# The products behind a cross-attention walk: whole float32 operands against high and low halves in three passes

## The edit

The weights of the 31 products (three for query, key and value, twelve of the SwiGLU block, sixteen of the experts) become 31 groups of 1 MB, 512 inputs by 512 outputs each. Seven groups are loaded during the walk; the others stream through a ring of eleven slots, each loaded when the group eleven places before it has been used. ScalarE copies each group's weights to a high half in fp32r, into a ring of eight; the low half is written over the raw weights, by GpSimd alone for the first seven groups and by GpSimd and VectorE, half each, for the others. Activations are split too: ScalarE copies the turned rows to a high half, VectorE subtracts the low half, where before VectorE copied them whole. TensorE makes three passes a group in fp32r: high activations by high weights, high by low, low by high. The output product keeps whole operands. The router's product is split as well, and stands inside the first expert group. The diff, cut to its core (transfers, splits, products):

```diff
+GK, GQ, GV = 0, 1, 2
+GG, GU, GD = (3, 5, 7, 10), (4, 6, 8, 11), (9, 12, 13, 14)
+GF_, GP = (15, 16, 17, 19, 21, 23, 25, 27), (18, 20, 22, 24, 26, 28, 29, 30)
+NG = 31
+NG_EARLY = 7
+RAWS, HIS = 11, 8
+EARLY = NG_EARLY * KC * D
...
+POOL_PIECES = [(g, h) for g in range(NG_EARLY) for h in range(2)] + [(g, 1) for g in range(NG_EARLY, NG)]
+EXPERT_HIGH = [(23,), (24,), (25, 26), (27,), (28, 29), (30,), (), ()]
+POOL_LN3 = POOL_PIECES.index((17, 1))
+DVE_PIECES = [(g, 0) for g in range(NG_EARLY, NG)]
...
+        def raw(g):
+            r = g % RAWS
+            if r < NG_EARLY:
+                return early[:, r * KC * D:(r + 1) * KC * D].rearrange("p (k n) -> p k n", k=KC)
+            return raw_x[r - NG_EARLY][:, :, :]
+        def low(g):
+            return w_lo[g % RAWS]
...
+        def low_half(eng, g, h):
+            eng.wait_ge(w_hi_ready, 2 * g + h + 1)
+            ks = slice(2 * h, 2 * h + 2)
+            return eng.tensor_tensor(low(g)[:, ks, :], raw(g)[:, ks, :], w_hi[g % HIS][:, ks, :].bitcast(f32),
+                                     ALU.subtract)
...
+            def load_group(g):
+                sp.dma_start(raw(g).rearrange("p (h k) n -> p h (k n)", h=2),
+                             stream_in[2 * g:2 * g + 2, :, :].rearrange("h p f -> p h f")).then_inc(slot_loaded[g % RAWS], 16)
+            sp.wait_ge(v_done, NT)
+            sp.dma_start(w_o[:, :, :], wo_in).then_inc(wo_loaded, 16)
+            sp.wait_ge(f_done, JOBS * NT)
+            load_group(7)
+            load_group(8)
...
-            sp.dma_start(w_o[:, :, :], wo_in).then_inc(wo_loaded, 16)
-            sp.dma_start(swi_b[:, :], swib_in).then_inc(swib_loaded, 16)
-            sp.dma_start(w_out[:, :, :], wout_in).then_inc(wout_loaded, 16)
-            sp.dma_start(fc0[:, :, :], fc_in[0, :, :, :]).then_inc(fc0_loaded, 16)
...
+            load_group(9)
+            load_group(10)
+            for g in range(RAWS, NG):
+                sp.wait_ge(group_used, g - RAWS + 1)
+                load_group(g)
...
+            def low_pieces(a, b):
+                for g, h in POOL_PIECES[a:b]:
+                    low_half(pool, g, h).then_inc(w_lo_pool, 1)
+            pool.wait_ge(kf_lo_ready, NT + 1)
+            low_pieces(0, 2)
...
+            low_pieces(2, 6)
             rstd(2, 8, 2)
             for i in range(2):
+                low_pieces(6 + i, 7 + i)
...
+            low_pieces(8, POOL_LN3)
             rstd(3, 8, 1)
+            low_pieces(POOL_LN3, len(POOL_PIECES))
...
+            def weight_high(g):
+                wait_loaded(act, g)
+                if g >= HIS:
+                    act.wait_ge(group_used, g - HIS + 1)
+                for h in range(2):
+                    weight_half(g, h)
+            def weight_half(g, h):
+                ks = slice(2 * h, 2 * h + 2)
+                act.activation(w_hi[g % HIS][:, ks, :], raw(g)[:, ks, :], ACT.Copy).then_inc(w_hi_ready, 1)
...
+            act.wait_ge(v_done, TILES * LAST)
+            weight_half(0, 0)
+            tile_last(NT - 1, 1)
+            weight_half(0, 1)
             for b in range(2):
                 features_high_last(b)
+            weight_half(1, 0)
...
+            weight_half(1, 1)
...
+            act.wait_ge(f_done, JOBS * NT)
+            for g in (2, 3, 4):
+                weight_high(g)
+            act.wait_ge(kv_done, NT + 1)
+            for g in (5, 6):
+                weight_high(g)
...
+            def turned_high(n):
+                for b in range(2):
+                    act.wait_ge(actT_done, 2 * n - 1 + b)
+                    act.activation(act_hi[:, 2 * b:2 * b + 2, :], turn_ps[b][:, 0:2 * P].rearrange("p (k t) -> p k t", k=2),
+                                   ACT.Copy).then_inc(act_hi_ready, 1)
+            def hidden_high(n):
+                act.wait_ge(hidT_done, n + 1)
+                act.activation(hid_hi[n % 2][:, :, :], f_ps[n % 2][:, :].rearrange("p (k t) -> p k t", k=KC), ACT.Copy)\
+                   .then_inc(hidT_hi_ready, 1)
...
+            act.wait_ge(tail_small_loaded, 16 * 4)
+            act.activation(wr_hi[:, :, :], w_router[:, :, :], ACT.Copy).then_inc(wr_hi_ready, 1)
+            weight_high(7)
+            act.wait_ge(group_used, GK + 1)
...
+            weight_high(8)
...
             act.activation(eq[:, :], k_ps[0], ACT.Sigmoid, scale=stat[:, 11:12]).then_inc(gateq_ready, 1)
-            for n in range(DFF // D):
-                act.wait_ge(g_done, n + 1)
+            weight_high(9)
...
+            nd = DFF // D
+            for n in range(nd):
+                act.wait_ge(group_used, GG[n] + 1)
                 if n >= 2:
                     act.wait_ge(hid_ready, n - 1)
                 act.activation(gate[:, n % 2, :], k_ps[n % 2], ACT.Sigmoid).then_inc(gateg_ready, 1)
+                if n == 0:
+                    weight_high(11)
+                    weight_high(12)
+                if n == 1:
+                    weight_high(13)
+                    hidden_high(0)
+                    weight_high(14)
+                if n == 2:
+                    weight_high(15)
+                    hidden_high(1)
+                    weight_high(16)
+                    weight_high(17)
+                if n == 3:
+                    weight_high(18)
+                    hidden_high(2)
+                    weight_high(19)
+                    weight_high(20)
+                    hidden_high(3)
+            weight_high(21)
+            weight_high(22)
+            turned_high(4)
...
+            for n in range(2 * nd):
+                expert_high(n)
+                if n >= 1:
+                    hidden_high(nd + n - 1)
+                for g in EXPERT_HIGH[n]:
+                    weight_high(g)
+            hidden_high(3 * nd - 1)
...
+            def wait_low(g, h):
+                if (g, h) in DVE_PIECES:
+                    pe.wait_ge(w_lo_dve, DVE_PIECES.index((g, h)) + 1)
+                else:
+                    pe.wait_ge(w_lo_pool, POOL_PIECES.index((g, h)) + 1)
...
+            def hi_hi(g, ps, x, cols, start, turned=0):
+                pe.wait_ge(w_hi_ready, 2 * g + 2)
                 for k in range(KC):
                     if turned and k % 2 == 0:
+                        pe.wait_ge(act_hi_ready, 2 * (turned - 2) + 1 + k // 2)
+                    pe.matmul(ps, x[:, k, :], w_hi[g % HIS][:, k, cols], start=start and k == 0, stop=False)
+            def hi_lo(g, ps, x, cols):
+                for k in range(KC):
+                    if k % 2 == 0:
+                        wait_low(g, k // 2)
+                    pe.matmul(ps, x[:, k, :], low(g)[:, k, cols], start=False, stop=False)
...
+            def lo_hi(g, ps, x, cols, stop, turned=0):
+                for k in range(KC):
+                    if turned and k % 2 == 0:
                         pe.wait_ge(actT_ready, 2 * turned - 1 + k // 2)
-                    last = pe.matmul(ps, act_t[:, k, :], w[:, k, at:at + n], start=start and k == 0,
-                                     stop=stop and k == KC - 1)
+                    last = pe.matmul(ps, x[:, k, :], w_hi[g % HIS][:, k, cols], start=False, stop=stop and k == KC - 1)
                 return last
+            full = slice(0, D)
+            def group(g, ps, turned=0):
+                hi_hi(g, ps, act_hi, full, True, turned)
+                hi_lo(g, ps, act_hi, full)
+                lo_hi(g, ps, act_lo, full, True, turned).then_inc(group_used, 1)
...
-            pe.wait_ge(early_loaded, 16 * NPIECE)
-            rows(k_ps[1], act_T, w_qkv, D, turned=2).then_inc(qkv_done, 1)
+            group(GK, k_ps[1], 2)
+            group(GQ, k_ps[0])
...
-            rows(v_ps[0], act_T, w_qkv, 2 * D).then_inc(qkv_done, 1)
+            pe.wait_ge(expk_ready, 1)
+            pe.matmul(f_ps[0][:, :], tri[:, :], wexp, start=True, stop=True).then_inc(cum_done, 1)
+            group(GV, v_ps[0])
...
-            def hidden_down(n, w, at, first, last_one):
...
+                x_hi, x_lo = hid_hi[n % 2], hid_lo[n % 2]
+                pe.wait_ge(hidT_hi_ready, n + 1)
+                for b in range(2) if last_one else (0,):
+                    ps, cols = (half_ps[b], slice(b * D // 2, (b + 1) * D // 2)) if last_one else (down_ps, full)
+                    hi_hi(g, ps, x_hi, cols, first or last_one)
+                    hi_lo(g, ps, x_hi, cols)
+                    pe.wait_ge(hidT_ready, n + 1)
+                    last = lo_hi(g, ps, x_lo, cols, before_last or last_one)
+                    if last_one and b == 0:
+                        last.then_inc(half_done, 1)
+                last.then_inc(group_used, 1)
...
+                    group(GG[n], k_ps[n % 2], 0 if n else 3)
+                    group(GU[n], v_ps[n % 2])
...
-                    hidden_down(n - 2, w_out, (n - 2) * KC, n == 2, n == nd + 1)
+                    hidden_down(n - 2, GD[n - 2], n == 2, n == nd, n == nd + 1)
...
```

(217 more changed lines are left out.)

48 lines of the change are left out of this document (12 added, 36 removed).

## The computation

```python
# cross-attention with linear features, 16 heads: the long walk over the context
q, k, v = heads(ln(x), Wq, bq), heads(ctx, Wk, bk), heads(ctx, Wv, bv)
qp, kp = relu(q @ Wqf.T), relu(k @ Wkf.T) * mask
x = x + ((qp @ (kp.T @ v)) / (qp @ kp.sum(0) + 1e-8)) @ Wo.T + bo
# gated causal attention and SwiGLU
z = ln(x)
q, k, v = split(rms(z) @ w_qkv.T, 3)              # w_qkv 1536 x 512
w = exp(rms(k))
y = sigmoid(rms(q)) * (cumsum(w * v) / (cumsum(w) + 1e-6))
u, g = split(y @ w_swiglu.T, 2)                   # w_swiglu 4096 x 512
x = x + z + (u * silu(g)) @ w_out.T               # w_out 512 x 2048
# two experts, the better one of each row
z = ln(x)
logits = z @ w_router.T                           # w_router 2 x 512
h = z @ w_fc[e].T                                 # w_fc 2 x 2048 x 512
a = where(h >= 0, h, 0.5 * h) ** 2
x = x + pick(a @ w_proj[e].T, argmax(logits)) * softmax(logits).max()
```

## Baseline

| | |
|---|---|
| median of three runs | 890.89 us |
| profiled execution: time, span | 890.36 us, 888.5 us |
| busy: TensorE, its weight load | 876.2 us (99%), 727.3 us (82%) |
| busy: VectorE, ScalarE, GpSimd | 617.1 us (69%), 509.8 us (57%), 362.8 us (41%) |
| granted TensorE clock | 1.0 |
| TensorE busy in 779.93 to 823.07 us (SwiGLU block) | 43.14 us of 43.14 |
| TensorE busy in 827.25 to 888.50 us (experts) | 58.71 us of 61.25 |

### One profiled run, no edit

How to read it: one execution, slowest core, us unless ns; L and a number is a source line. 1 busy time by engine, 2 the same in 40 slices (tenths; PEclk the granted TensorE clock), 3 DMA queues, 4 the chain that set the end, 5 groups by cost and what they waited for, 6 DMA issues and landing times.

```text
span 888.5 us, 14323 instructions
## 1 busy us (share of the span) xinstructions
PE 876.2 (99%) x4590; PEld 727.3 (82%) x4590; DVE 617.1 (69%) x1003; ACT 509.8 (57%) x920; POOL 362.8 (41%) x208
## 2 busy tenths in 40 slices
PE   8999999999999999999999999999999999899998
PEld 7888888888888888888888888888888898447566
DVE  5777777777777777777777777777777786522422
ACT  5666666666666666666666666666666664100000
POOL 2544444444444444444445445444454331000000
PEclk9999999999999999999999999999999999999999
DMA  7212121212010101010101010101010003946500
GB/s 263 95 49 95 49 94 47 94 47 94 24 47 24 47 24 47 24 47 24 47 24 47 24 47 24 47 24 47 24 48 25 1 3 120 424 189 260 214 1 13
DMA packets 12839, 64.13 MB, mean 72 GB/s; under 512 B 1936, under 2 KB 2704, under 8 KB 11664
## 3 DMA queue, kind: packets, MB, share of 16 engines
q1 hardware_dynamic: 12096, 63.58, 19.2%
q10 hardware_dynamic: 720, 0.25, 0.1%
HBM read 63.56 MB, written 0.26 MB: 72 GB/s over the span
## 4 chain that ended last, share of the span: by engine, by line
PE 97%; DVE 1%; DMA 1%; issue 0%; ACT 0%; SPq 0%; DVEq 0%; ACTq 0%
PE kv_ps L672 11%; PE f_ps L659 10%; PE v_bank L575 10%; PE v_bank L576 10%; PE k_bank L575 10%; PE k_bank L576 10%; PE v_bank L577 10%; PE k_bank L577 10%; PE kv_ps L844 5%; PE v_bank L743 3%; PE k_bank L743 2%; PE kv_ps L743 2%; DMA early<-in_wk 1%; PE f_ps L734 1%; PE v_bank L680 1%; PE f_ps L764 0%
## 5 line engine op out<-in xcount | busy, mean ns | idle before, releaser
L348 POOL TENSOR_TENSOR ksum_acc<-ksum_acc,kf 128x1024 f32<-128x1024 f32 x96 | 230.7, 2403 | 190.0 <-DVE kf L946 190.0
L437 ACT ACTIVATE fb<-f_ps 128x256 f32<-128x256 f32 x392 | 149.6, 382 | 173.4 <-PE f_ps L659 167.1
L939 DVE TENSOR_TENSOR kf<-f_ps,fb 128x256 f32<-128x256 f32 x392 | 165.3, 422 | 109.0 <-ACT fb L437 103.5
L341 POOL TENSOR_TENSOR ctx_lo<-ctx_raw,ctx_hi 128x512 fp32r<-128x512 f32 x92 | 119.5, 1299 | 170.2 <-ACT ctx_hi L412 170.2
L659 PEld LDWEIGHTS f_ps<-bd,keys 128*128 128x128 f32 x784 | 146.3, 188 | 33.6 <-issue 1.3
L659 PE MATMUL f_ps<-bd,keys 128*128 128x256 f32 x784 | 155.9, 281 | 1.2 <-DVE kf L939 1.2
L575 PE MATMUL v_bank<-wv_hi,ctx_lo 128*128 128x512 f32 x388 | 153.2, 395 | 0.0
L575 PE MATMUL k_bank<-ctx_hi,wk_lo 128*128 128x512 f32 (+1 forms) x392 | 152.8, 390 | 0.0
L576 PE MATMUL v_bank<-wv_lo,ctx_hi 128*128 128x512 f32 x388 | 152.7, 393 | 0.0
L576 PE MATMUL k_bank<-ctx_lo,wk_hi 128*128 128x512 f32 (+1 forms) x392 | 152.3, 388 | 0.0
L577 PE MATMUL v_bank<-wv_hi,ctx_hi 128*128 128x512 f32 x388 | 151.0, 389 | 0.0
(11 more groups left out here) (190 smaller groups left out, 810.2 us busy)
## 6 DMA issues: line engine op xcount, KB each, us to landing
ctx_raw<-in_ctx SPq DMA_DIRECT2D x46, 512.0 KB, 3.3
early<-in_early SPq DMA_DIRECT2D x14, 512.0 KB, 4.2
swi_b<-in_swib SPq DMA_DIRECT2D x1, 4096.0 KB, 14.0
w_out<-in_wout SPq DMA_DIRECT2D x1, 4096.0 KB, 23.2
fc<-in_fc SPq DMA_DIRECT2D x1, 4096.0 KB, 34.0
early<-in_proj SPq DMA_DIRECT2D x1, 4096.0 KB, 12.3
swi_b<-in_fc SPq DMA_DIRECT2D x1, 4096.0 KB, 13.5
w_out<-in_proj SPq DMA_DIRECT2D x1, 4096.0 KB, 12.1
```

Of the source, the lines that this page charges most:

```text
L341: pool.tensor_tensor(ctx_lo[:, s, :, cols], raw[:, :, t % 2 * P:(t % 2 + 1) * P], ctx_hi[:, s, :, cols].bitcast(f32), ALU.subtract).then_i ...
L348: pool.tensor_tensor(ksum_acc[:, :].rearrange("p (j f) -> p j f", f=P), ksum_acc[:, :].rearrange("p (j f) -> p j f", f=P), kf[:, t % 2, :, ...
L437: act.activation(fb[:, i % 2, :, :], f_ps[i % 2][:, :].rearrange("p (j x f) -> p j x f", j=2, x=2) [:, :, 1, :], ACT.Copy).then_inc(fb_rea ...
L939: dve.tensor_tensor(kf[:, t % 2, 2 * i:2 * i + 2, :], f_ps[i % 2][:, :].rearrange("p (j x f) -> p j x f", j=2, x=2)[:, :, 0, :], fb[:, i % ...
```

## Forecast, written ahead of the run

TensorE was taken to bound the last 125 us, behind the walk, at full granted clock. The 28 later groups give 18 us, less 2 us for waits: 890.9 - 16 gives 875 us, between 869 and 883.

## Measured

The edit cost 0.92% of the run time.

The changed kernel takes 899.47 us, median of four runs (899.2 to 899.8), against 891.4 us before, measured beside it: a ratio of 1.0092, with a 95% interval of 1.0074 to 1.0109. It is slower by 8 us where 16 us less had been forecast.

The account below looks back on a forecast made before the run.

Parts of the forecast that it names:

- The products: Behind the walk: twelve passes of 0.23 us, 2.8 us a group against 3.44, gain about 0.65 us each, 20 in all.
- Keeping up: Behind the first seven groups, each group takes 2.1 us of ScalarE and 2.4 of GpSimd, less than TensorE's 2.8.
- The size of the waits: Behind the walk: 2 us taken off the 18 us gained by the 28 later groups, leaving 16.
- The order before the SwiGLU block: ScalarE splits two groups (4.2 us) before the copy TensorE awaits, eating the query, key and value groups' 2 us.
- GpSimd's fourteen first halves: Low halves of the first seven groups, 34 us of GpSimd, could hold TensorE by 1 to 2 us.
- The strongest other side: Splits pace the tail in series, 4.5 us a group against 3.44, adding 33 us: 924 us; slower given 0.03.

## Looking back

### Why the prediction was wrong

**What set the outcome.** VectorE and GpSimd held each other up in SBUF: the change puts GpSimd's subtracts, which read SBUF, beside instructions of VectorE that read both operands from it. With GpSimd's subtracts cut to two columns and the rest of the change in place the kernel took 875.3 us instead of 899.5; with GpSimd kept busy for as long by memsets, which do not read SBUF, 875.4 us. So 24 us of the tail come from GpSimd's reads beside VectorE's instructions, with the lower TensorE clock that followed the waits. The unchanged kernel, with 38 subtracts added to GpSimd behind the walk whose results nothing uses, rose from 891.8 to 899.0 us.

**The products: right.** The forecast took 2.8 us for a group in three passes against 3.44 us for whole float32, from the walk's 0.23 us a pass. Measured: 2.76 us. TensorE's busy time fell from 876.2 to 866.3 us although its passes ran partly at a lower clock.

**Keeping up: the step that failed.** Each engine's load a group was compared with TensorE's 2.8 us, with the durations of the walk: 1.06 us for a high half on ScalarE, 2.4 for a low half on GpSimd, 1.24 on VectorE. ScalarE's held (1.05 us). The other two were lone times. In the walk GpSimd's two instructions a tile fall where VectorE works mostly on PSUM operands, as in this tile of the kernel before (VectorE's only instruction on two SBUF operands, then GpSimd's sum and low half; start us, us):

```profile
607.05 1.23 DVE L952 TENSOR_TENSOR kf<-kf 128x1024 fp32r<-128x1024 f32 x1 [0.41 <-ACT kf L443]
```

```profile
604.69 2.40 POOL L348 TENSOR_TENSOR ksum_acc<-ksum_acc,kf 128x1024 f32<-128x1024 f32 x1 [1.86 <-DVE kf L946]
608.96 1.29 POOL L341 TENSOR_TENSOR ctx_lo<-ctx_raw,ctx_hi 128x512 fp32r<-128x512 f32 x1 [1.87 <-ACT ctx_hi L412]
```

GpSimd's sum ended at 607.09 us and its next instruction began after VectorE's had ended at 608.28, so in the walk the two hardly met. Behind the walk, where GpSimd before the change stood nearly idle (its last six slices on the page are 0), it now subtracts mostly without a pause: VectorE's halves cost 2.0 to 2.25 us on average, and GpSimd's 2.7 to 2.8.

**The size of the waits: the term that was mis-sized.** The forecast took 18 us off for the products and gave back 2 us for all waits; against the 891.4 us measured before, what was lost came to 26 (899.5 - 891.4 + 18), the lower clock included. The forecast looked only at the added instructions. Much of the loss fell on old ones that stand on the path: the two products by the reciprocal denominators (0.84 to 4.1 us together), the router's scalars (two of them from 0.16 us to over 2; TensorE stood 7.3 us before the first expert's transposes), and the eight expert squares (0.75 to 1.73 us on average), the first six each followed by two low halves in VectorE's order (4.5 us for the pair in every other round, 2.35 in the rest). On the chain that ended last the router's instructions are 5.9 us longer than before, the first six squares 7.8 us and the three stretched pairs of halves 6.6 us longer than the others; together that is more than was lost there, since with GpSimd's subtracts cut the chain runs mostly through TensorE. Against the run with GpSimd's subtracts cut, the key product starts 5.2 us later (770.16 against 765.00), the first SwiGLU product 6.9, the first expert product 10.8 and the end of the last product 24.1 (895.01 against 870.92): more than half of the loss, 13.3 us, came after the first expert product had started.

**The order before the SwiGLU block: right in size, by another path.** Two weight copies on ScalarE ahead of the one that TensorE waits for were to eat the 2 us of the query, key and value groups. With GpSimd's subtracts cut the first SwiGLU product starts at 779.66 us against 779.93 before: hardly anything gained. But the chain of waits there runs through the first cumulative sum, which now follows the whole query group, and VectorE's reciprocal of it (3.37 us, ended at 775.7); before, the value product ended at 776.4 and set the same point. ScalarE's weight copies ended at 779.1 us, just as the transposes did whose copy stood behind them, so no run shows that they cost anything.

**GpSimd's fourteen first halves: not seen.** The low halves of the first seven groups, all GpSimd's, were to hold TensorE by 1 to 2 us. No wait of TensorE in the weight groups ended with GpSimd.

**The strongest other side: the direction, not the mechanism.** It was put as ScalarE's and GpSimd's splits in series, 924 us. Neither paced the tail: with memsets that kept GpSimd busy for as long as its subtracts it took 875.4. With VectorE's halves cut instead of GpSimd's the kernel took 888.6 us: VectorE's added work matters too, but through the waits that it meets; with GpSimd out of the way all of it fits.

**The clock came second.** TensorE, at a granted clock of 1.00 throughout the tail before, fell to half of it, 1.2 of 2.4 GHz, after such waits. Stretches of the kernel after (us, busy times and instructions of PE, PEld, DVE, ACT and POOL, granted clock, DMA share, GB/s):

```profile
762.10:765.40 3.30, 3.30 (x10) 2.65 (x10) 2.23 (x2) 0.30 (x1) 1.74 (x1) 0.55 0.00 0
...
845.70:847.50 1.80, 1.80 (x6) 1.49 (x5) 1.80 (x1) 1.39 (x2) 1.43 (x1) 0.50 0.04 9
```

The first follows 1.3 and 2.1 us without a matmul, the second 7.3 us. The output product took 5.4 us there and 3.7 before. With GpSimd's subtracts cut it took 3.7 again. At the first SwiGLU group the lower clock stayed: with the subtracts cut the granted clock was 0.50 from 779.7 to 783.2 us, and that group took 5.1 us instead of 2.76. These 2.3 us were in no term of the forecast. So it is in part luck that the run without the subtracts, 875.3 us, lands on the forecast's 875: the 2 us that it allowed for waits that did not come stand in for this loss.

The Trainium skill states the rule in "SBUF — State Buffer", section "Who interferes with whom": a VectorE instruction with two SBUF inputs contends with a GpSimd instruction that reads SBUF and not with one that only writes it, and VectorE's instructions in a two-port mode, which a scalar instruction with one tensor input can enter, contend as well. The runs agree: squares of 1.73 us beside GpSimd's subtracts took 0.75 beside memsets, and the one-input scalar instruction took 2.41 and 0.99 against 0.55 alone; no run here shows its mode.

### What to carry to other kernels

Work moved to GpSimd was not free for VectorE here: its instructions on two SBUF operands waited, and one scalar instruction from SBUF to SBUF did, while subtracts with an operand in PSUM kept their 0.68 us. Before such a move, list the VectorE instructions on the path of these kinds, and charge each with a wait of about one GpSimd instruction (2.4 us here), and more where several may be queued. A duration taken from a stretch where two engines take turns is a lone time and says nothing about the two running at once. A short instruction that the profile shows at the length of another engine's instruction is probably waiting.

### What the runs showed that was not expected

A held VectorE instruction does not always get in between two GpSimd instructions: in the profiled execution with VectorE's halves cut to two columns, one such subtract lasted 14.27 us beside six of GpSimd's in a row, 2.35 us each, and ended with the last. In the kernel after, where VectorE's halves are long, the two engines mostly took turns (VectorE's halves at most 3.44 us, GpSimd's at most 3.42). The same page of the Trainium skill, section "SBUF: two separate sides", says that whichever of the two engines starts first has the pair of SBUF ports that they share for the whole instruction while the other blocks; the wait here went through six instructions and not one, and there the measurement decides. Why it did not end earlier stays open. VectorE's reciprocal of 128x512 within SBUF kept its 3.35 us beside GpSimd's subtracts (3.35 before), so not every SBUF instruction of VectorE is held.
